# First cross attention with rounded probability and context factors, and rounded columns taken straight from the accumulation bank

### Which function is being tuned?

```python
xn = layernorm(ctx, gamma_media, beta_media)           # (4, 1024, 256)
ln = layernorm(x, gamma_lat, beta_lat)                 # (4, 64, 256)
q = (ln @ Wq + bq) * 128 ** -0.5                       # 8 heads x 128
k, v = split(concatenate([xn, ln], axis=1) @ Wkv + bkv)  # 1088 keys
attn = softmax(einsum('bhid,bhjd->bhij', q, k), axis=-1)
out = einsum('bhij,bhjd->bhid', attn, v)
return out.reshape(4, 64, 1024) @ Wo + bo
```

### What was edited?

Probabilities and context are each split into a rounded high part and a low part, and the product becomes three float32r products (high x high, high x low, low x high). ScalarE writes the high part of the turned probabilities, VectorE subtracts; GpSimd splits the context of each batch. The media bias no longer goes into the columns (it is taken off the latents' keys), so ScalarE writes the rounded columns straight from the bank and VectorE the low part from the same bank. The maxima and exponentials go by bank, and a score bank is released after its own exponential. The scaling of the probabilities is split between ScalarE (first 512) and VectorE. To make room, several tables are loaded later, and the expert bias split, the pooled weight and one small weight product move behind the loop.

```diff
 # room and loads
+ctx_hi = [... F32R, offset=at_rows + i * 8192) for i in range(2)]
+ctx_lo = [... F32R, offset=at) for at in (at_ctx, at_ctx + 4 * KT * C, at_ring + ..., at_w)]
+pt_hi = nc.alloc_sbuf_tensor_at("sb_pt_hi", [P, 2, 9, C], F32R, offset=at_pt)
+pt_lo = [... F32R, offset=at) for at in (at_rows + 2 * 8192, at_wvo)]
-fill = {(2, 0): 0, (2, 2): 1, (3, 0): 2, (3, 1): 3}
+fill = {(2, 0): 0, (2, 1): 1, (2, 2): 2, (3, 0): 3} if b == 0 else {(1, 2): 0, (2, 0): 1, (2, 2): 2, (3, 0): 3}
 # sync: rows after pv_done 12; small, mask and erows after pv_done 16
-sp.dma_start(rows ...); sp.dma_start(small ...); sp.dma_start(erows ...); sp.dma_start(maskb ...)   # early
+sp.wait_ge(sem["pv_done"], 12)
+sp.dma_start(rows ...)
+sp.wait_ge(sem["pv_done"], 2 * KC * B)
+sp.dma_start(small ...); sp.dma_start(maskb ...); sp.dma_start(erows ...)
 # GpSimd
-pool.tensor_copy(xnt[:, b % 2, :, S:S0], lnt[:, :, b * N:(b + 1) * N])
+pool.tensor_copy(xnt[:, b % 2, :, S:S0], lat_less[:, :, b, 0:N])
+def ctx_parts(b):
+    if b >= 2:
+        pool.wait_ge(sem["pv_done"], 4 * (b - 1))
+    for half_of in range(2):                       # 128 x 1024 each
+        pool.tensor_copy(ctx_hi[b % 2][:, part, :], ctx(b)[:, part, :])
+    pool.wait_ge(sem["prep_psum"], 4 * (b + 1))
+    for half_of in range(2):
+        pool.tensor_tensor(ctx_lo[b][:, part, :], ctx(b)[:, part, :], ctx_hi[b % 2][:, part, :], ALU.subtract)
+    ins.then_inc(sem["ctx_split"], 1)
 ctx_norm(1)
+ctx_parts(0)
 ctx_norm(2)
 latent_keys(2)
-quantise_weights()
+ctx_parts(1)
 ctx_norm(3)
 latent_keys(3)
+ctx_parts(2)
+quantise_weights()
+ctx_parts(3)
 # ScalarE
-act.activation(exact(b, c, part) if b else cols_hi[:, 0, c, part], prep_bank(b, f), ACT.Identity, bias=col("bm", c), scale=col("gm", c))
-if b:
-    act.activation(cols_hi[:, b % 2, c, part], exact(b, c, part), ACT.Copy).then_inc(sem["cols_hi"], 1)
+act.activation(cols_hi[:, b % 2, c, part], prep_bank(b, f), ACT.Copy, scale=col("gm", c)).then_inc(sem["cols_hi"], 1)
-act.activation(prob[:, k % 2, 0:S], scores[:, 0:2, :], ACT.Exp, ...)
-act.activation(prob[:, k % 2, S:S0], scores[:, 2, 0:N], ACT.Exp, ...).then_inc(sem["exp_done"], 1)
+for j, part in enumerate((slice(0, 512), slice(512, S), slice(S, S0))):
+    act.activation(prob[:, k % 2, part], scores[:, j, ...], ACT.Exp, ...).then_inc(sem["exp_done"], 1)
+def scale_first(k):
+    act.wait_ge(sem["rinv_ready"], k + 1)
+    act.activation(prob[:, k % 2, 0:512], prob[:, k % 2, 0:512], ACT.Copy, scale=rinv[:, k:k + 1])
+def pt_rounded(k, j):
+    act.activation(pt_hi[:, (k // 2) % 2, 4 * j:4 * j + 4, lo:lo + P], bk(3 + (3 * k + j) % 2), ACT.Copy)
+def latents_to_u(m):
+    act.activation(u_lat, bk(6 + m % 2)[:, 256:512], ACT.Copy)
 # ScalarE's step
 for b, f in preps(k, 0):
     columns_hi(b, f)
+if 1 <= k <= TILES_A:
+    pt_rounded(k - 1, 0)
+    pt_rounded(k - 1, 1)
 exp_a(k)
+scale_first(k)
 ...
+latents_to_u(k - 3)
 # VectorE
-v.tensor_tensor(cols_lo[...], exact(b, c, part), cols_hi[...], ALU.subtract)
+v.scalar_tensor_tensor(cols_lo[...], prep_bank(b, f), col("gm", c), cols_hi[...], ALU.mult, ALU.subtract)
-v.tensor_reduce(mx2[:, k, 0:1], scores[:, 0:2, :], XY, ALU.max)
+v.tensor_reduce(most[:, 0:1], scores[:, 0, :], X, ALU.max)      # after s_first
+v.tensor_reduce(most[:, 1:2], scores[:, 1, :], X, ALU.max)      # after s_ready
-ins = v.tensor_copy(pt[:, (k // 2) % 2, 4 * j:4 * j + 4, lo:lo + P], bk(3 + n % 2))
+ins = v.tensor_tensor(pt_lo[(k // 2) % 2][...], bk(3 + n % 2), rounded, ALU.subtract)   # after pt_hi
-link(v.tensor_copy(u_lat, latents))
-v.tensor_scalar(prob[:, k % 2, :], prob[:, k % 2, :], rinv[:, k:k + 1], None, ALU.mult)
+v.tensor_scalar(prob[:, k % 2, 512:S0], prob[:, k % 2, 512:S0], rinv[:, k:k + 1], None, ALU.mult)
 # TensorE, pv_a
+pe.wait_ge(sem["ctx_split"], b + 1)
 for k in range(KT):
-    mm(bk(6 + c)[:, 0:256], ctx(b)[:, k, c * P:(c + 1) * P], pt[:, i % 2, k, :], start=k == 0, stop=k == KT - 1)
+    mm(bk(6 + c)[:, 0:256], hi, pt_hi[:, i % 2, k, :], start=k == 0, stop=False)
+    mm(bk(6 + c)[:, 0:256], hi, pt_lo[i % 2][:, k, :], start=False, stop=False)
+    mm(bk(6 + c)[:, 0:256], lo, pt_hi[:, i % 2, k, :], start=False, stop=k == KT - 1)
 # TensorE, scores_a: bank j waits for exp_done 3 * (k - 1) + 1 + j instead of the whole tile's
 # TensorE, prep: waits for cols_lo (VectorE) instead of prep_done (ScalarE) of the fill before
 # behind the loop: bias_c split on GpSimd (was ScalarE and VectorE in the loop),
 # pooled_weight() on VectorE in the first expert layer, vo_product() there on TensorE
-keep_clock(bk(0), 20)
+vo_product()
+keep_clock(bk(0), 17)
```

More of the change, by code:

```diff
@@ L83 @@
 SMALL = ("attn", "next", "wo1", "wq", "wk", "wv", "wo")
-LOADS = ("x", "cols", "rows", "wq0", "wkt0", "wvo0", "wqkv", "tables")
+LOADS = ("x", "cols", "wq0", "wkt0", "wvo0", "wqkv", "tables")
 EVENTS = LOADS + (
@@ L146, in perceiver @@
         gbd = sb("gbd", [P, P])
+        fw = sb("fw", [P, KC])
+        taps = sb("taps", [P, 3])
+        at_wvo = (nc.sbuf_base + 31) // 32 * 32
         wvo = sb("wvo", [P, G, C])
@@ L159, in bias_parts @@
         def bias_parts():
-            return [slice(i, min(i + KC * C, BIAS_C)) for i in range(0, BIAS_C, KC * C)][:BIASES]
+            return [slice(i, min(i + KC * C, BIAS_C)) for i in range(0, BIAS_C, KC * C)]
         def col(name, i=0):
@@ L243, in perceiver @@
         cols_hi = nc.alloc_sbuf_tensor_at("sb_cols_hi", [P, 2, KC, S0], F32R, offset=at_xnt)
+        ctx_hi = [nc.alloc_sbuf_tensor_at(f"sb_ctx_hi{i}", [P, KT, C], F32R, offset=at_rows + i * 8192) for i in range(2)]
+        ctx_lo = [nc.alloc_sbuf_tensor_at(f"sb_ctx_lo{i}", [P, KT, C], F32R, offset=at)
+                  for i, at in enumerate((at_ctx, at_ctx + 4 * KT * C, at_ring + 4 * (4096 + 2048), at_w))]
+        pt_hi = nc.alloc_sbuf_tensor_at("sb_pt_hi", [P, 2, 9, C], F32R, offset=at_pt)
+        pt_lo = [nc.alloc_sbuf_tensor_at(f"sb_pt_lo{i}", [P, KT, C], F32R, offset=at)
+                 for i, at in enumerate((at_rows + 2 * 8192, at_wvo))]
         lo_place = (2, 3, 1, 3)
-        def exact(b, c, part):
-            return wA[:, lo_place[b], :].rearrange("p (k n) -> p k n", k=KC)[:, c, part]
         cols_lo = nc.alloc_sbuf_tensor_at("sb_cols_lo", [P, 4, KC, S], F32R, offset=at_w)
@@ L437, in _ @@
             sp.dma_start(wv0, wv0_in.rearrange("(k p) n -> p k n", p=P)).then_inc(sem["wvo0"], 16)
+            sp.wait_ge(sem["pv_done"], 12)
+            sp.dma_start(rows[:, :], rows_in.partition_broadcast(P).rearrange("p a n -> p (a n)")).then_inc(sem["wqkv"], 16)
             sp.wait_ge(sem["s_ready"], TILES_A)
             sp.dma_start(wo0, wo0_in.rearrange("(h p) n -> p h n", p=P)).then_inc(sem["wvo0"], 16)
+            sp.wait_ge(sem["pv_done"], 2 * KC * B)
+            sp.dma_start(small[:, :, :, :], small_in.rearrange("m (k p) n -> p m k n", p=P)).then_inc(sem["tables"], 16)
+            for i in range(2):
+                sp.dma_start(maskb[i * N:(i + 1) * N, :].bitcast(I32), mask_in).then_inc(sem["tables"], 16)
+            sp.wait_ge(sem["consts"], 4)
+            for lo in (0, LO_ROW):
+                sp.dma_start(erows[lo:lo + E, :], erows_in).then_inc(sem["tables"], 16)
             sp.wait_ge(sem["y0_psum"], 2)
@@ L613, in _ @@
             ctx_root(0).then_inc(sem["ctx_rstd"], 1)
-            pool.wait_ge(sem["lat_done"], 2)
+            pool.wait_ge(sem["lat_done"], 3)
             latent_keys(0)
             latent_keys(1)
+            def ctx_parts(b):
+                if b >= 2:
+                    pool.wait_ge(sem["pv_done"], 4 * (b - 1))
+                for half_of in range(2):
+                    part = slice(4 * half_of, 4 * half_of + 4)
+                    ins = pool.tensor_copy(ctx_hi[b % 2][:, part, :], ctx(b)[:, part, :])
+                link(ins)
+                pool.wait_ge(sem["prep_psum"], 4 * (b + 1))
+                for half_of in range(2):
+                    part = slice(4 * half_of, 4 * half_of + 4)
+                    ins = pool.tensor_tensor(ctx_lo[b][:, part, :], ctx(b)[:, part, :], ctx_hi[b % 2][:, part, :].bitcast(F32),
+                                             ALU.subtract)
+                ins.then_inc(sem["ctx_split"], 1)
             pool.wait_ge(sem["ctx_first"], 2)
             ctx_norm(1)
+            ctx_parts(0)
             ctx_norm(2)
             latent_keys(2)
-            quantise_weights()
+            ctx_parts(1)
             ctx_norm(3)
             latent_keys(3)
+            ctx_parts(2)
+            quantise_weights()
+            ctx_parts(3)
             pool.wait_ge(sem["s_ready"], TILES_A)
             pool.memset(arena_q[:, 3072:4096], 0.0).then_inc(sem["zeroed"], 1)
+            pool.wait_ge(sem["pv_done"], 2 * KC * B)
+            pool.memset(bias_c[:, :].bitcast(F32), 0.0).then_inc(sem["consts"], 1)
             norm_root(1)
+            tables_loaded(pool)
+            link(pool.tensor_copy(bias_c[0:E, 0:BIAS_C], erows[0:E, 0:BIAS_C]))
+            for part in bias_parts():
```

(72 more changed lines are left out.)

130 lines of the change are left out of this document (52 added, 78 removed).

### What did one profiled run look like?

One profiled execution on the slowest core, in us unless ns is written; L12 is line 12 of the kernel. 1 busy time (PEld: TensorE's weight loads), 2 busy tenths in 40 slices (PEclk: granted clock), 3 DMA queues, 4 the chain that ended last, 5 costly groups with the idle time before them and its releaser, 6 DMA issues.

```text
span 482.0 us, 8636 instructions
## 1 busy us (share of the span) xinstructions
PE 426.6 (89%) x3380; PEld 329.8 (68%) x3380; DVE 342.5 (71%) x848; ACT 204.8 (42%) x403; POOL 93.9 (19%) x119
## 2 busy tenths in 40 slices
PE   6999899999999999646689877999997988999984
PEld 3887788888898888312443445766775555899984
DVE  2885899978867632789752258899984677868772
ACT  1542743515623101147211056878870350557650
POOL 6136068590000000000000038426001000000000
PEclk9999999999999999897789997999999898999998
DMA  8990200000000200998072199542245000059600
GB/s 254 354 270 17 87 2 1 1 1 0 2 0 1 87 1 0 358 378 311 1 261 88 41 255 373 118 125 53 90 150 202 1 2 1 0 175 314 212 0 24
DMA packets 38602, 55.61 MB, mean 115 GB/s; under 512 B 1408, under 2 KB 31632, under 8 KB 38560
## 3 DMA queue, kind: packets, MB, share of 16 engines
q1 hardware_dynamic: 38560, 55.04, 36.0%
HBM read 54.77 MB, written 0.26 MB: 114 GB/s over the span
## 4 chain that ended last, share of the span: by engine, by line
PE 70%; DVE 16%; issue 8%; ACT 2%; DMA 2%; POOL 1%; SPq 0%; POOLq 0%; DVEq 0%
PE bank L1844 11%; PE scores L1807 10%; PE scores L2348 6%; PE scores L2177 3%; PE bank L2194 3%; PE scores L2162 3%; PE bank L2177 3%; PE bank L2366 3%; PE scores L1826 3%; PE scores L2366 2%; DMA sb_ctx<-in_ctx 2%; PE scores L1699 2%; PE scores L2088 2%; PE bank L1860 2%; PE bank L1846 1%
## 5 line engine op out<-in xcount | busy, mean ns | idle before, releaser
L1485 DVE CUSTOM_DVE_ANT_0 sb_wA<-scores,sb_maskb 128x1024 f32<-128x1024 f32 x32 | 38.9, 1217 | 4.7 <-PE scores L2162 4.7
L1807 PE MATMUL scores<-sb_cols_hi,sb_qs 128*128 128x512 f32 x128 | 40.1, 416 | 1.3 <-ACT sb_prob L740 1.1
L738 ACT ACTIVATE sb_prob<-scores,sb_nmax 128x1024 f32<-128x1024 f32 x16 | 17.8, 1113 | 54.8 <-DVE sb_nmax L1127 54.7
L885 ACT ACTIVATE sb_wA<-sb_wA,sb_nmax 128x1024 f32<-128x1024 f32 x32 | 36.8, 1151 | 5.4 <-DVE sb_nmax L1485 4.4
L1699 PE MATMUL scores<-sb_identb 128*128 128x512 bf16 x119 | 32.0, 429 | 7.9 <-DVE sb_arena_o L1379 6.0
L581 POOL TENSOR_TENSOR sb_rstd<-sb_var,sb_half 128x2 f32<-128x2 f32 (+1 forms) x5 | 3.9, 774 | 174.3 <-DVE sb_var L1020 122.2
L1121 DVE TENSOR_REDUCE sb_mx<-scores 128x1 f32<-128x1024 f32 x16 | 19.6, 1224 | 15.7 <-PE scores L1812 15.7
L1699 PEld LDWEIGHTS scores<-sb_identb 128*128 128x128 bf16 x119 | 12.7, 108 | 24.1 <-issue 12.3
L1844 PE MATMUL bank<-sb_pt,sb_ctx 128*128 128x256 f32 x128 | 29.0, 379 | 0.0
L1807 PEld LDWEIGHTS scores<-sb_cols_hi,sb_qs 128*128 128x128 f32 x128 | 23.7, 195 | 7.3 <-ACT sb_prob L740 1.3
L1844 PEld LDWEIGHTS bank<-sb_pt,sb_ctx 128*128 128x128 f32 x128 | 23.7, 190 | 2.9
(11 more groups left out here) (514 smaller groups left out, 1147.1 us busy)
## 6 DMA issues: line engine op xcount, KB each, us to landing
sb_ctx<-in_ctx SPq DMA_DIRECT2D x6, 1024.0 KB, 8.7
sb_xnt<-in_ctxt SPq DMA_DIRECT2D x32, 128.0 KB, 6.1
sb_ring<-in_w1b SPq DMA_DIRECT2D x4, 1024.0 KB, 9.0
sb_ring<-in_w2b SPq DMA_DIRECT2D x4, 1024.0 KB, 10.8
sb_wA<-in_w1b SPq DMA_DIRECT2D x4, 1024.0 KB, 4.9
sb_wA<-in_w2b SPq DMA_DIRECT2D x4, 1024.0 KB, 7.6
sb_ring<-in_w2a SPq DMA_DIRECT2D x3, 1024.0 KB, 7.6
sb_ring<-in_w1a SPq DMA_DIRECT2D x2, 1024.0 KB, 7.4
```

Of the source, the lines that this page charges most:

```text
L885: act.activation(smd[:, at, :], smd[:, at, :], ACT.Exp, bias=nmax[:, k:k + 1], scale=-1.0, accum_out=sums[:, k, 0:1]).then_inc(sem["expd_d ...
L1485: v.tensor_tensor_reduce(smd[:, k % SCORE_BUFFERS, :], pair, maskb[:, :], -1.0 / 16.0, -MASKED * 100.0, ALU.add, ALU.min, nmax[:, k:k + 1] ...
L1807: mm(bk(j), qs[k % 2][:, part, c, :], columns[:, c, j * 512:(j + 1) * 512], start=n == 0, stop=n == 3 * KC - 1)
```

### How fast was the old version?

| | us |
|---|---|
| median of 3 runs | 482.73 |
| lowest, highest | 480.08, 482.84 |
| the profiled execution: time | 483.68 |
| its span in the trace | 482.0 |
| TensorE (PE) busy in it | 426.6 |
| VectorE (DVE) busy | 342.5 |
| ScalarE (ACT) busy | 204.8 |
| GpSimd (POOL) busy | 93.9 |
| PE, DVE, ACT, POOL busy within 84 to 108 us | 24.00, 20.74, 8.04, 18.50 |

### Did it help?

Run time stayed within half a per cent, up by 0.45%.

| | before | after |
|---|---|---|
| median, us (20 runs each, same chips) | 481.20 | 483.01 |
| lowest to highest | 477.19 to 483.98 | 480.36 to 485.78 |
| ratio, 95% interval | | 1.0045 [1.0024, 1.0066] |
| span of the profiled execution | 482.0 | 482.2 |
| last product with the latents in the loop starts at | 180.9 | 179.5 |

The kernel is slower by 0.45%, about 2.2 us by the ratio, where 8.8 us less were forecast. In the traces the attention loop ends only 1.4 us earlier, and everything behind it takes 2.0 us longer (296.9 us against 294.9 between the last two rows of the table).

A forecast was written before the change was run, and what follows sets the result against it. TensorE was taken to bound the kernel where the change acts. From 482.7 us, 9.3 for the cheaper products and 1.5 for early gaps came off, 2.0 for the pooled weight was added: 473.9 us, range 468.5 to 479.5.

The forecast's parts named there:

- The product's price: Product with the context in the attention loop: 24 rounded instructions at 0.120 us, 2.88 us instead of 3.46, 0.58 less.
- all on the path that sets the end: Attention loop: the cheaper product's gain over 16 products, 9.3 us, shortens the kernel in full.
- must follow: Loop steps: VectorE and ScalarE keep up with TensorE, at 6.2 and 5.7 us in a step of 7.5.
- GpSimd beside VectorE: Loop: GpSimd's four instructions per batch take about 10.2 us in four steps; working beside VectorE helps stretch steps in the rival.
- the rival: Loop: engine hand-offs and GpSimd beside VectorE stretch steps beyond 8.06 us, about 493 us; slower by over 1%: chance 0.08.
- The first three steps: Start of the loop: releasing score banks one by one takes some 1.5 us out of TensorE's gaps.
- The pooled weight: First expert layer: three vector instructions at 0.68 us each add about 2 us, perhaps on the path.

The follow-up runs named there:

- three costs mended: Kernel after the change with short GpSimd context-split instructions, expert bias split from the first qkv product, integer weights' transposes two steps later: 476.07 us, ratio 0.9900.

### Why was the prediction wrong?

The prediction was 473.9 us; the kernel measured 483.01 us, outside its range of 468.5 to 479.5 and on the other side of no change.

- **The product's price** was right. Three rounded products in place of one plain float32 product were to take 2.88 us instead of 3.46; they took 2.94 to 2.96, with starts 0.12 us apart, and steps without a column fill fell from 8.1 to 7.5 us.
- **The step that failed: the gain was taken as "all on the path that sets the end", with nothing in the sum for new waits.** With one plain float32 product of the high parts in place of the three, everything else as after the change, the kernel took 489.78 us, 5.5 us more by the ratios, and the loop ended 7.0 us later: most of the cheaper product's gain is on the path. But the rest of the change lengthened the loop by 5.6 us, so that it ended only 1.4 us earlier. TensorE's gaps in the loop grew from 3.0 to 11.4 us.
- **The main cause of the measured outcome is these new waits in the loop, first of all at the one bank through which the column transposes of the second to fourth batch go.** TensorE waited for it four times, 7.3 us in all. After the change three of the second batch's fills (groups of four transposes), before it two, fall into one step of the loop that has no product with the context to cover them, and that step took 13.7 us instead of 8.2. With two more banks for those fills it took 8.6 us, the loop ended 2.9 us earlier, and the kernel took 479.64 us, 0.9969 [0.9941, 0.9997] of the time before and 3.6 us below the kernel after the change. That VectorE instead of ScalarE now releases the bank is not shown to be the cost: with the release handed back to ScalarE and the new places of the fills kept, the step took 14.0 us, since ScalarE comes to the second fill behind the exponentials and its scaling, and the kernel took 487.59 us. With the old places too it took 488.16 us, and the loop ended 6.8 us later, with new waits for low columns and for low parts of the turned probabilities.
- **The clock adds to the waits.** Behind the two longest of them the granted clock was 0.57 for 3.2 us, and the scores of one tile took 4.07 us instead of 2.87; with the two more banks they took 2.88. The prediction has no term for it.
- **The other engines "must follow" was judged by averages**: 6.2 us of VectorE and 5.7 us of ScalarE in a step of 7.5. The plain steps did run at 7.5 us (in one of them VectorE was busy for 4.57 us and ScalarE for 5.45), but the steps with fills do not look like the average.
- **GpSimd beside VectorE** was named only in the rival, as a longer step throughout; the steps were not longer throughout. Its four instructions for a batch were put at 10.2 us and took 7.0 (2.03 and 4.94). It cost in two places. In the loop, leaving out its subtraction gave 2.4 us (ratio 0.9995 [0.9969, 1.0022]) and took 1.8 us of TensorE's gaps away. Behind the loop, where the prediction put nothing of it, the moved split of the expert bias lengthened VectorE's normalisation from 0.73 to 1.98 us; started one stage later, it gave 4.2 us back (0.9957 [0.9925, 0.9988]). Of these the trace shows 2.5 to 2.9 us as the split's; the last 1.5 us are one group of products in the last expert layer that ran at half clock in the one trace and at full clock in the other.
- **Moved work that the prediction did not price**: the transposes of the integer weights now stand right behind the value products and wait 2.4 us for ScalarE to empty their bank. With them two steps later, the bias split moved and GpSimd's instructions cut short, the kernel took 476.07 us, 0.9900 [0.9871, 0.9930].
- **The first three steps** were to lose 1.5 us of gaps. The waits there fell only from 1.4 to 1.2 us: the two for the exponentials, 0.5 and 0.6 us, became one of 0.15, but one of 0.35 us for VectorE's read of the turned probabilities became one of 1.05. TensorE still gained 1.8 us by the third tile's latent scores (46.0 - 30.6 us before, 43.5 - 29.9 after), for the trace before has there a stretch at half clock (0.52 from 34.7 to 38.2 us) that the trace after has not. Two other traces, without GpSimd's subtraction and with its short instructions, have such a stretch there too (0.57 from 34 to 38 us), though nothing in the kernel differs up to that point, so that this part came by luck and not by the change.
- **The pooled weight** was to cost 2 us in the first expert layer. It cost nothing that shows: TensorE starts that layer's bias product at 254.3 us before and 254.4 after, and stands at 287.3 and 287.4 us behind it.

What stays open: the costs overlap, so that their sum (2.9, 2.4, 2.4 and 4.2 us) is not an account to the tenth. Of the third batch's waits, the one of 1.34 us went with GpSimd's subtraction; the one of 1.10 us was never taken away. The median granted clock was 0.950 in the twenty executions of the kernel after, and 0.954 to 0.957 in the three sets of executions of the kernel before that stood beside the experiments. How much of the 2.2 us is that clock, and how far the new waits brought it down, no run separates.

### What carries over to other kernels?

When a change makes the bounding engine's work cheaper, go through the buffers that are handed over: for each one, count how many hand-overs share it in one step, and write down what each engine of the chain does ahead of the release, in the step where most hand-overs meet and not in the average step. Here a second and a third bank in one step gave back 3.6 us, and a change of the engine that empties the bank gave back nothing. Work moved onto GpSimd cost here where VectorE had an SBUF-to-SBUF instruction on the path at that moment; look at the place where it lands as closely as at the one that it leaves. A cheaper product was worth 0.58 us in each plain step, 9.3 us over 16, and 8.4 us of new gaps took nearly all of it. Compare the granted clock of two traces stretch by stretch before a difference between them is put down to the change.

### What did the runs show of the hardware?

VectorE instructions differ in how they meet GpSimd. The scaling of the probabilities (128x576, SBUF to SBUF) took 0.52 us alone and up to 1.78 beside GpSimd; the subtraction of the queries (128x256, two SBUF inputs) 0.41 and up to 2.38. The 32 subtractions that read one input from a bank took 678 to 694 ns wherever they stood:

```profile
L1206 DVE TENSOR_SCALAR sb_prob<-sb_prob,sb_rinv x16: 519/522/1778, 34.1 to 167.5; 128x576 f32<-128x576 f32 x16
```

```profile
L1149 DVE TENSOR_TENSOR sb_qs<-sb_arena_q,sb_qs x16: 394/413/2378, 25.8 to 152.3; 128x256 fp32r<-128x256 f32 x16
...
L1185 DVE TENSOR_TENSOR sb_pt_lo<-scores,sb_pt_hi x32: 678/681/694, 39.5 to 170.7; 128x512 fp32r<-128x512 f32 x32
```

(Shortest, median and longest in ns, after the change.) The Trainium skill states in "SBUF — State Buffer", section "SBUF: two separate sides", that GpSimd and VectorE share a pair of ports as an exclusive lock: whichever starts first has the pair for its whole instruction and the other is held back, where the VectorE instruction is in a two-port mode or, against a GpSimd instruction that reads SBUF, has two SBUF inputs. The trace agrees as to who is held: the 2.38 us stretch starts 0.35 us into a GpSimd subtraction of about 2.5 us and ends about 0.3 us behind its end.

New was that VectorE's scaling can stay held through a row of short GpSimd instructions that stand back to back. With the context rounded in eight copies of 0.35 us each, timeline of GpSimd, then of VectorE, in the kernel with three costs mended:

```profile
41.10 2.82 POOL L631 CAST sb_ctx_hi<-sb_ctx 128x256 fp32r<-128x256 f32 x8
```

```profile
41.80 2.43 DVE L1207 TENSOR_SCALAR sb_prob<-sb_prob,sb_rinv 128x576 f32<-128x576 f32 x1
```

VectorE's 0.52 us instruction ended only at 44.23 us, 0.31 us after the last copy, at 43.92; by the Trainium skill's rule of one whole instruction a wait of at most one copy was to be expected, and here the measurement decides. The same trace has it twice more, 2.57 us from 77.67 and 1.77 us from 103.40, both ending 0.31 us after the last copy. Between the eight short subtractions that follow, of 0.72 us or more each, the subtraction of the queries was let in: it took 0.75 us at most. Eight copies also took 2.82 us where two of four times the size took 2.03.
